# Attention on Trainium2: both f16 parts of the probabilities made by rows and turned by transposing DMAs, in another order of the engines

### What does this kernel compute?

```python
h = tok(x, ...)                        # 32 batches of 256 rows x 512, from a state-space table
n = layernorm(h)
scores  = einsum('bci,bcj->bij', n, n) # 512 x 512 for each batch
weights = softmax(scores, axis=-1)
h = h + einsum('bij,bcj->bci', weights, n)
h = h + moe(layernorm(h))              # 8 experts, the best 2, gates, silu(x w1) * (x w3), then w2
```

### Which lines change?

TensorE no longer turns the probabilities. ScalarE writes the high part as `probs * row_inv` from the f32 tile in SBUF, VectorE writes `probs * row_inv - high` as the low part, both by rows into one tile `p_parts` with two slots, and one DMA for each block of 128 rows turns both parts into `p_t`. The division is gone as a step. The f32 tile has three slots instead of four. The scores are now taken in the order 0, 1, 2, 3. The three `A` banks are shared in another way, the router writes to `A[2]`, and every engine has another order in its step. Two identity constants that nothing read are gone.

```diff
-            G.tensor_copy(T["ident_b"][:], T["ident"][:]).then_inc(consts_set, 1)
-            G.tensor_copy(T["ident16"][:], T["ident"][:]).then_inc(consts_set, 1)
...
-    SCORE_BANK, TURN_BANK, H_BANK, CONTEXT_BANK = (0, 2, 1, 2), (0, 1, 2, 1), (0, 2), (0, 1)
+    SCORE_BANK, H_BANK, CONTEXT_BANK = (2, 0, 1, 0), (2, 1), (1, 2)
+    EXP_SLOT, PART_SLOT = (0, 1, 2, 0), (0, 1, 0, 1)
+    R_BANK = A[2]
...
 # sync
+                def turn_parts(b, i):
+                    if not first(b):
+                        sp.wait_ge(context_ready, HC * b)
+                        sp.sem_inc(sp_held, 1)
+                    sp.wait_ge(p_lo_ready, LC * b + i + 1)
+                    sp.sem_inc(sp_held, 1)
+                    sp.dma_start_transpose(W["p_t"][:, i, :, :, :].rearrange("j n k t -> j (n k) t"),
+                                           W["p_parts"][:, PART_SLOT[i], :, :].rearrange("t n l -> t (n l)"))\
+                        .then_inc(parts_turned[i], DMA)
-    load_h(a); turn_y(u, 0); turn_gated(v, 1); turn_y(u, 1); turn_x(t, 1); turn_x(t, 0); turn_gated(u, 0)
-    store(v, 0); store(v, 1)
+    load_h(a); turn_x(t, 1); turn_gated(v, 0); turn_y(u, 0); turn_parts(t, 1); turn_x(t, 0); turn_y(u, 1)
+    turn_gated(v, 1); turn_parts(t, 2); turn_parts(t, 3); store(v, 0); turn_parts(a, 0); store(v, 1)
...
 # tensor
-                def turn_probs(b, i):
-                    pe.wait_ge(probs_ready, LC * b + DIVIDE_PLACE[i])
-                    ...
-                    for j in range(LC):
-                        last = transpose(nc, A[TURN_BANK[i]][:, j * P:(j + 1) * P], W["probs"][:, i, j * P:(j + 1) * P],
-                                         ident, start=(j == 0), stop=(j == LC - 1))
-                    last.then_inc(probs_turned, 1)
...
                 def context(b, c):
                     if c == 0:
-                        pe.wait_ge(p_lo_ready, LC * b + LC)
+                        for i in range(LC):
+                            pe.wait_ge(parts_turned[i], DMA * b + DMA)
...
-                        mm(bank, hi, W["p_hi"][:, j, :], start=(j == 0), stop=False)
-                        mm(bank, hi, W["p_lo"][:, j, :], start=False, stop=False)
-                        last = mm(bank, lo, W["p_hi"][:, j, :], start=False, stop=(j == LC - 1))
+                        mm(bank, hi, W["p_t"][:, :, 0, j, :], start=(j == 0), stop=False)
+                        mm(bank, hi, W["p_t"][:, :, 1, j, :], start=False, stop=False)
+                        last = mm(bank, lo, W["p_t"][:, :, 0, j, :], start=False, stop=(j == LC - 1))
-    turn_h(t, 1); context(u, 0..1); up(v, 1, 0..1); scores(t, 1); scores(t, 0); scores(t, 2); down(v, 0)
-    scores(t, 3); turn_probs(t, 0..1); up(u, 0, 0); turn_h(a, 0); router(u, 0..1); turn_probs(t, 2..3)
-    up(u, 0, 1); down(v, 1)
+    context(u, 0); scores(t, 1); context(u, 1); scores(t, 2); scores(t, 3); up(v, 1, 0); turn_h(a, 0..1)
+    up(v, 1, 1); down(v, 0); up(u, 0, 0..1); router(u, 0..1); down(v, 1); scores(a, 0)
...
 # scalar
                 def probs_hi(b, i):
-                    act.wait_ge(probs_turned, LC * b + TURN_PLACE[i])
-                    S.activation(W["p_hi"][:, :, i * P:(i + 1) * P],
-                                 A[TURN_BANK[i]][:].rearrange("j (k i) -> j k i", k=LC), ACT.Copy).then_inc(p_hi_ready, 1)
+                    act.wait_ge(inverse_ready, LC * b + i + 1)
+                    ...  # and the part slot's DMA before
+                    S.activation(W["p_parts"][:, PART_SLOT[i], 0, :], W["probs"][:, EXP_SLOT[i], :], ACT.Copy,
+                                 scale=W["row_inv"][:, i:i + 1]).then_inc(p_hi_ready, 1)
-    exp(t, 2); probs_hi(t, 0..1); exp(t, 3); probs_hi(t, 2..3); gap_exp(u); keep_h(a, 0); whole(0, a, 0)
-    high(0, a, 0); silu(u, 0, 0..1); high(0, a, 1); keep_h(a, 1); whole(0, a, 1); high(1, t, 0)
-    silu(u, 1, 0); whole(1, t, 0); silu(u, 1, 1); warm_exp(); high(1, t, 1); whole(1, t, 1); exp(a, 1); exp(a, 0)
+    whole(0, t, 0); keep_h(t, 0); probs_hi(u, 3); high(0, t, 0); whole(0, t, 1); high(0, t, 1); silu(v, 0, 0)
+    gap_exp(v); warm_exp(); keep_h(t, 1); silu(v, 0, 1); exp(t, 0); probs_hi(t, 0); exp(t, 1); whole(1, u, 0)
+    high(1, u, 0); probs_hi(t, 1); exp(t, 2); high(1, u, 1); whole(1, u, 1); exp(t, 3); silu(v, 1, 0..1); probs_hi(t, 2)
...
 # vector
-                def divide(b, i):
-                    dve.wait_ge(exp_ready, LC * b + EXP_PLACE[i])
-                    V.reciprocal(W["row_inv"][:, i:i + 1], W["row_sum"][:, i:i + 1]).then_inc(att_chain, 1)
-                    dve.wait_ge(att_chain, LC * b + DIVIDE_PLACE[i])
-                    V.tensor_scalar(W["probs"][:, i, :], W["probs"][:, i, :], W["row_inv"][:, i:i + 1], None, ALU.mult)\
-                        .then_inc(probs_ready, 1)
+                def inverse(b, i):
+                    dve.wait_ge(exp_ready, LC * b + i + 1)
+                    V.reciprocal(W["row_inv"][:, i:i + 1], W["row_sum"][:, i:i + 1]).then_inc(inverse_ready, 1)
...
-                    V.tensor_tensor(W["p_lo"][:, :, cols], A[TURN_BANK[i]][:].rearrange("j (k i) -> j k i", k=LC),
-                                    W["p_hi"][:, :, cols], ALU.subtract).then_inc(p_lo_ready, 1)
+                    V.scalar_tensor_tensor(out=W["p_parts"][:, PART_SLOT[i], 1, :], in0=W["probs"][:, EXP_SLOT[i], :],
+                                           scalar=W["row_inv"][:, i:i + 1], in1=W["p_parts"][:, PART_SLOT[i], 0, :],
+                                           op0=ALU.mult, op1=ALU.subtract).then_inc(p_lo_ready, 1)
+    probs_lo(t, 0); add_context(u, 1); inverse(t, 1); y_moments(u, 1); row_max(t, 2); gated(v, 0, 1)
+    inverse(t, 2); row_max(t, 3); probs_lo(t, 1); x_moments(a, 0..1); inverse(t, 3); gated(v, 1, 0..1)
+    probs_lo(t, 2..3); result(v, 0); top_two(u); top_places(u); result(v, 1); gate(u); row_max(a, 0)
+    gated(u, 0, 0); add_context(t, 0); inverse(a, 0); y_moments(t, 0); row_max(a, 1)
```

More of the change, by code:

```diff
@@ L295, in _ @@
             S.activation(T["sh"][:], T["rad"][:], ACT.Sin, scale=0.5).then_inc(sines_ready, 1)
-            act.wait_ge(consts_set, 8)
+            act.wait_ge(consts_set, 6)
             for some in LO_HALVES:
@@ L549, in tower @@
     x_turned = sem("x_turned")
+    h_kept = sem("h_kept")
     moments_ready = [sem("x_moments_ready"), sem("y_moments_ready")]
@@ L562, in tower @@
     exp_ready = sem("exp_ready")
-    probs_ready = sem("probs_ready")
-    probs_turned = sem("probs_turned")
+    inverse_ready = sem("inverse_ready")
+    parts_turned = [sem(f"parts_turned{i}") for i in range(LC)]
     p_hi_ready = sem("p_hi_ready")
@@ L580, in tower @@
     stored = sem("stored")
-    att_chain = sem("att_chain")
     stats_ready = [sem("x_stats_ready"), sem("y_stats_ready")]
@@ L599, in final, with late @@
         return isinstance(b, int) and b == B - 1
+    def late(b, n):
+        return isinstance(b, int) and b >= B - n
     def run(engine, step):
@@ L660, in step @@
                     load_h(a)
+                if t is not None:
+                    turn_x(t, 1)
+                if v is not None:
+                    turn_gated(v, 0)
                 if u is not None:
                     turn_y(u, 0)
+                if t is not None:
+                    turn_parts(t, 1)
+                    turn_x(t, 0)
+                if u is not None:
+                    turn_y(u, 1)
                 if v is not None:
                     turn_gated(v, 1)
-                if u is not None:
-                    turn_y(u, 1)
                 if t is not None:
[L668 to L671, removed]
+                    turn_parts(t, 2)
+                    turn_parts(t, 3)
                 if v is not None:
                     store(v, 0)
+                if a is not None:
+                    turn_parts(a, 0)
+                if v is not None:
                     store(v, 1)
@@ L717, in low @@
                         pool.dma_start(W["down"][:], D["w2"].rearrange("e f d -> f e d")).then_inc(weights_here, DMA)
+                if v is not None:
+                    norm(v, 1, 1)
+                    low(1, v, 0)
+                    low(1, v, 1)
                 if t is not None:
+                    norm(t, 0, 0)
                     norm(t, 0, 1)
+                    low(0, t, 0)
+                    low(0, t, 1)
                 if u is not None:
                     norm(u, 1, 0)
[L723 to L731, removed]
             run(pool, step)
@@ L743, in scores @@
                     pe.wait_ge(x_lo_ready, HC * b + HC)
-                    if i == 0 and not first(b):
+                    if i == 0 and not early(b, 2):
+                        pe.wait_ge(router_read, b - 1)
+                    if i == 0 and early(b, 2):
+                        pe.wait_ge(x_hi_ready, HC * b + 1)
+                    if i == 1 and not early(b, 1):
+                        pe.wait_ge(exp_ready, LC * b)
+                    if i == 2 and not early(b, 1):
```

(219 more changed lines are left out.)

9 lines of the change are left out of this document (3 added, 6 removed).

### What does the profiler show before the change?

One profiled execution on the slowest core, in us unless ns is written; L12 is line 12 of the kernel. 1 busy time (PEld: TensorE's weight loads), 2 busy tenths in 40 slices (PEclk: granted clock), 3 DMA queues, 4 the chain that ended last, 5 costly groups with the idle time before them and its releaser, 6 DMA issues.

```text
span 1013.1 us, 21178 instructions
## 1 busy us (share of the span) xinstructions
PE 894.1 (88%) x5376; PEld 521.0 (51%) x5376; DVE 847.8 (84%) x2222; ACT 653.4 (64%) x1141; POOL 393.6 (39%) x617
## 2 busy tenths in 40 slices
PE   0019999917999999999999999999999999999996
PEld 0019999903455555555555555555555555555542
DVE  7998999805888888888888888888888888888884
ACT  5716666624676767776676777776766777666652
POOL 1336666563333333333333333333333333333420
PEclk9999999957999999999999999999999999999998
DMA  1002222192344444333333444444444333333433
GB/s 37 0 13 61 66 66 65 41 132 55 83 112 111 114 115 109 104 104 104 104 104 104 114 114 112 119 121 114 114 114 114 104 104 104 104 104 104 108 100 104
DMA packets 237168, 95.52 MB, mean 94 GB/s; under 512 B 215393, under 2 KB 224993, under 8 KB 237153
## 3 DMA queue, kind: packets, MB, share of 16 engines
q1 hardware_dynamic: 227664, 92.20, 34.3%
q0 software_dynamic: 9488, 3.15, 2.9%
HBM read 15.09 MB, written 16.78 MB: 31 GB/s over the span
## 4 chain that ended last, share of the span: by engine, by line
PE 74%; POOL 2%; DVE 2%; issue 1%; ACT 1%; DMA 1%; POOLq 0%; DVEq 0%; SPq 0%; ACTq 0%
PE bank L827 21%; PE bank L838 11%; PE bank L64 8%; PE bank L756 6%; PE bank L801 6%; PE bank L757 5%; PE bank L802 5%; PE bank L758 5%; PE bank L803 5%; PE bank L813 1%; POOL up L686 1%; DVE hidden L1043 0%; DVE p_lo L1010 0%; DMA hidden_t<-hidden 0%; DMA yt<-y 0%
## 5 line engine op out<-in xcount | busy, mean ns | idle before, releaser
L827 PE MATMUL bank<-up,yt 128*128 128x512 bf16 x1024 | 236.7, 379 | 2.3 <-DMA yt<-y 1.5
L518 PE MATMUL mix<-p,q 128*128 128x128 f32 x512 | 103.1, 283 | 78.5 <-DVE q L475 78.5
L699 POOL TENSOR_SCALAR scale<-moments 128x1 f32<-128x1 f32 x128 | 28.3, 221 | 335.3 <-DVE moments L984 335.0
L827 PEld LDWEIGHTS bank<-up,yt 128*128 128x128 f16 x1024 | 100.0, 98 | 109.5 <-DMA yt<-y 1.9
L1043 DVE SCALAR_TENSOR_TENSOR hidden<-bank,gates,silu 128x128 bf16<-128x128 f32 x512 | 143.6, 343 | 9.6 <-ACT silu L893 9.5
L888 ACT ACTIVATE p_hi<-bank 128x512 f16<-128x512 f32 x128 | 69.6, 595 | 111.3 <-PE bank L64 111.3
L997 DVE TENSOR_REDUCE neg_max<-bank 128x1 f32<-128x512 f32 x128 | 88.2, 689 | 60.9 <-PE bank L758 60.9
L838 PE MATMUL bank<-down,hidden_t 128*128 128x512 bf16 x512 | 121.9, 381 | 3.6 <-DMA hidden_t<-hidden 2.0
L518 PEld LDWEIGHTS mix<-p,q 128*128 128x128 f32 x512 | 78.7, 194 | 83.8 <-issue 83.8
L756 PE MATMUL bank<-x_hi 128*128 128x512 f16 x256 | 98.4, 384 | 23.5 <-POOL x_lo L713 21.5
L905 ACT ACTIVATE x_hi<-bank,shift,scale 128x512 f16<-128x512 f32 x64 | 49.5, 773 | 83.8 <-POOL shift L704 83.8
(11 more groups left out here) (147 smaller groups left out, 1761.8 us busy)
## 6 DMA issues: line engine op xcount, KB each, us to landing
out<-h_t SPq DMA_DIRECT2D x64, 256.0 KB, 2.1
h<-h_t SPq DMA_DIRECT2D x31, 512.0 KB, 3.2
c<-in_c SPq DMA_DIRECT2D x128, 64.0 KB, 2.2
up<-in_w POOLq DMA_DIRECT2D x16, 128.0 KB, 4.4
down<-in_w POOLq DMA_DIRECT2D x1, 1024.0 KB, 11.0
yt<-y SPq DMA_TRANSPOSE x64, 2.7
hidden_t<-hidden SPq DMA_TRANSPOSE x64, 2.7
xt_lo<-x_lo SPq DMA_TRANSPOSE x32, 2.8
```

The lines of the kernel that those rows point to most:

```text
L518: last = nc.tensor.matmul(PS[2 * p + s][:, h * P:(h + 1) * P], W[term][s][:, h, :, :].rearrange("p a1 a0 -> p (a1 a0)"), W["p"][p][:, :, s ...
L827: last = mm(F[2 * half + w][:], W["yt"][:, c, 0, k, :], W["up"][:, k, half, w, :], start=(k == 0), stop=(k == LC - 1))
```

### How long did it take before?

| | |
|---|---|
| median of 3 runs | 1017.12 us (1017.06 to 1017.67) |
| profiled execution | 1015.29 us, span 1013.1 us |
| PE, DVE, ACT, POOL busy | 88%, 84%, 64%, 39% |
| one batch in the steady state (`turn_h(t, 1)` at 502.52 and at 526.30 us) | 23.8 us |
| DMA packets of the span | 237168, of these under 512 B 215393 |

### Faster or slower?

The kernel now needs 6.5% more time.

| | before | after |
|---|---|---|
| median of 4 runs | 1017.38 us (1017.06 to 1017.67) | 1083.94 us (1082.31 to 1084.69) |
| ratio, 95% interval | | 1.065 (1.064 to 1.067), slower |
| span of the profiled execution | 1013.1 us | 1082.9 us |
| one batch in the steady state | 23.8 us | 25.7 us |

The window of one batch of the new kernel answers to the earlier trace rows. The first column is the length of the window, then the busy time of each engine.

What follows compares the result with a forecast made beforehand. The prediction took TensorE to bound the steady state: a 22.0 us floor plus 0.4 us stall, 22.4 us a batch, saves 1.4 x 31 = 43 us. With 2 us back in the drain, 1017 - 43 + 2 = 976 us, range 960 to 1004.

Steps and rivals of the forecast that it cites:

- TensorE's stream: Steady state: sixteen f32 transposes of the probabilities leave TensorE, 1.76 us a batch, for a floor of 22.0 us.
- VectorE about 19.0: VectorE's busy time a batch: four divisions of 0.49 us each go, from 20.90 to about 19.0 us.
- ScalarE about 20: ScalarE's busy time a batch: extra table loads and a somewhat dearer scaled copy bring 16.65 to about 20 us.
- the queue 18 to 19 us a batch: DMA queue's sum a batch: ten transposes instead of six, 1.55 us apart, with the load and two stores.
- The low part: VectorE's low part of the probabilities, read from SBUF with a multiplication, should cost about what it did before.
- Four table loads instead of two: ScalarE alternates silu and exp twice inside one batch, adding 2 x 1.28 us.
- So nothing exceeds 22.0 us by its sum: No engine or queue has a summed time a batch above 22.0 us, though four in-order queues stand at 85% and more.
- The tightest chain that I see: From h's transposes, ending 11.7 us into the batch, to the next scores at 20.7 us; arrives within about half a microsecond.
- The stall allowed: Waiting added to each batch's 22.0 us floor: 0.4 us, giving 22.4 us.
- The path to slower that the prediction named: DMA queue transposes waiting at the head, or ScalarE's table loads, hold a batch at 24.3 us: 1033 us; slower 0.14.
- Some 2 us come back in the drain: Last batch's softmax: a DMA's latency replaces a short transpose, which PE can't hide, adding some 2 us.

### Why was the prediction wrong?

The change was forecast to save 41 us, 976 from 1017 us, in a range of 960 to 1004. It cost 67 us. The main cause is the order in SyncE's in-order DMA queue. The turn of block 0 of the probabilities stands at its head for 8.2 us of each batch, waiting for the low part and for the context that still reads the single `p_t`. A store, the load of the next h and seven more transposes wait behind it and are then issued in one burst of 12.6 us, and the last of them, the turn of the gated hidden values, is what the down matmuls wait for. From the last matmul of context to the turn of block 0 are 0.6 us, the burst up to the turn of hidden is 12.6 us, down starts 2.9 us after that one is issued, and 9.6 us of matmuls lead back to the last one of the next context: a loop of 25.7 us. With the load and the second store moved ahead of the waiting turn and nothing else altered the kernel took 1034.0 us, so two copies in the wrong place cost about 50 of the 67 us.

- TensorE's stream was to lose 1.76 us a batch, from 23.8 to a floor of 22.0. Right as a floor: with the four turns by DMA left out after the first batch a batch took 22.7 us, of which 0.6 us is one stop.
- VectorE about 19.0, ScalarE about 20, the queue 18 to 19 us a batch: right in size (19.3, 20.2 and 17.5). The low part was to cost what it did; it took 803 ns instead of 684, 0.5 us more in a batch. Four table loads instead of two: right, and without weight, as a kernel with two of them taken away took 1085.1 us.
- "So nothing exceeds 22.0 us by its sum" was true and was used as if it bounded the batch; this is the step that failed. An in-order queue of which 17.5 us are work and 8.2 us are a stand at its head sets 25.7 us, though its sum is below 22. The prediction knew the diff's order of the queue and did not lay it on a time axis beside the end of context, so a loop of waits through the queue was missing from its sum.
- "The tightest chain that I see" was h's transposes, moments, norm and subtractions. The binding one began at the end of context and ran through the queue. The stall allowed was 0.4 us a batch; the batch came out 3.7 us above the floor.
- The path to slower that the prediction named, a transpose waiting at the head for work that stands later, is what happened. It had a chance of 0.14, and its price, 24.3 us a batch and 1033 us, was too low: the real one is 1.4 us a batch more, and the fill and drain came on top.
- "Some 2 us come back in the drain": too small. Between the transposes of h for batch 3 and batch 31, 28 batches, the time grew from 665.8 us (288.50 to 954.34) to 720.8 us (282.78 to 1003.57), 55 us. The rest of the span, fill and drain, grew from 347.3 to 362.1 us, 15 us. Without the turns after the first batch this rest is still 356.1 us. So the turns make 6 of the 15 us, and what makes the other 9 stays open.

It isn't the amount of DMA work. Leaving out the turns of blocks 2 and 3 alone, which are issued behind the turn of hidden, gave 1076.8 us; leaving out those of blocks 0 and 1, which are issued ahead of it, gave 1002.4 us, with the same bytes taken away. Nor is it the compute engines' new order, since all of it is in the kernel without the four turns after the first batch, which took 995.1 us in one run. Taking two of ScalarE's four table loads out of a batch changed nothing either (1085.1 us).

No kernel that does all the turns came below the kernel before; those at 995.1 and 1002.4 us leave turns out and only bound what could be had. What stays open is how much of the remaining 18 us, once the two copies are moved, a better order of the burst would give back: there a batch still takes 24.2 us, and down still waits 1.15 us for the turn of hidden. A second buffer for the turned probabilities was not tried. By the trace it would not go far alone, since VectorE ends the low part only 0.6 us before context ends.

### What carries over to other kernels?

A queue that issues in order is an engine like the others: write its issues of one period on a time axis, with the moment at which each one's inputs are there, and look for the one that comes last while others behind it are ready. Work that is ready early, such as loads of the next input and stores, belongs ahead of an issue that waits for the end of a long stage. Busy sums below the bound do not show that a pipeline with single buffers reaches the bound. Look for the loop that begins where a buffer comes free, and look as well at how close the second-last input is, since removing the last one gives only the distance between them.

### What did the runs show of the hardware?

A transposing DMA of 128 x 1024 two-byte values holds the queue for 1.23 us, and back to back such DMAs start 1.42 to 1.79 us apart. This is issue time and not pressure from the DMAs ahead: after 5.9 us without any issue, in the kernel without blocks 0 and 1, one took 1.25 us. Ten in a batch held the queue for 12.3 us and more of 25.7. The Trainium skill, "DMA: Bandwidth & Descriptors", "Issuing engines are not separate DMA queues", says that the time to initiate a DMA is usually small relative to the DMA itself. For these transposes the trace shows otherwise, and the measurement decides: 1.23 of the 2.8 us from issue to landing.

The load of h (512 KB) landed in 3.3 us, and a transposing DMA issued right behind it in 3.5 instead of 2.8 us, by the medians of the kernel after:

```profile
h<-h_t SPq DMA_DIRECT2D x4, 512.0 KB, 3.3
...
xt_lo<-x_lo SPq DMA_TRANSPOSE x4, 3.5
xt_hi<-x_hi SPq DMA_TRANSPOSE x4, 2.8
```

In the kernel with the load moved ahead of the turn of block 0, where the load stands alone, it landed in 2.9 us and the transpose `xt_lo` in 2.7 us.

ScalarE took 716 ns for a copy of 128x512 from SBUF scaled by a column, where the plain copy from PSUM had taken 594 ns; VectorE took 803 ns for multiply and subtract in SBUF, where the subtraction from PSUM had taken 684 ns.
